# Expert-attention inputs, gates, routing rows and logits computed inside the two cross-attention layers, with four-way scores in both

## The diff under test

`expert_inputs` and `route` are gone. In layer 0 each step of the pipeline also normalises, turns, splits and stores the row finished four steps before, and makes the gate logits of the row five back; ACT and POOL split the first head's weights in the first steps and the last. In layer 1 each step also normalises, stores and turns the row four back and makes the router logits of the row five back. Mean and squares move there from DVE to ACT, and the variance to POOL. The new turned rows and logits use the free half of `psA`. Both pipelines have two more closing steps. The scores of layer 1 are issued for all four groups of heads together, as those of layer 0 were; the order of the pieces is new in both layers. The first FFN expert's weights are loaded and split at the start of `expert_ffn`, in four pieces through two staging tiles, ahead of its first matmul. Left out of the diff: `turn_rows`, which differs from `turn_inputs` only in its semaphore, and the bodies of the two functions that are gone.

```diff
-def cross_attention(nc, layer, X, mv, rstd, expo, const, xw, xb, bvo, mneg, ctxT_dram, keep):
+def cross_attention(nc, layer, X, mv, rstd, expo, const, xw, xb, bvo, mneg, ctxT_dram, keep, following):
...
-        BEHIND, AHEAD = 4, 2
+        BEHIND, AHEAD = 6, 2
...
+            def store(b, u):
+                sp.wait_ge(rows_ready, b + 1)
+                sp.dma_start(xn_dram[bass.ds(b * T + 1, T)], rows[u][:]).then_inc(rows_out[u], 16)
+                sp.dma_start(sum_dram[bass.ds(b * T + 1, T)], row(X, b)).then_inc(x_out, 16)
...
+            def store_inputs(b, u):
+                sp.wait_ge(xl_done, b + 1)
+                sp.dma_start(xs_dram[bass.ds(b, 1)].rearrange("o p l c t -> p (o l) c t"), xs[u][:].bitcast(F32)).then_inc(xs_out[u], 16)
...
+                if later(b, 4):
+                    pe.wait_ge(l_copied if masked else e_done, b - 3)
...
+            def logits(b, u):
+                pe.wait_ge(rT_ready, b + 1)
+                if not later(b, 1):
+                    pe.wait_ge(wr_in, 16)
+                for c in range(KC):
+                    ins = nc.tensor.matmul(psA[:, KC * T:KC * T + FE], rT[u][:, c, :], wr[:, c, :], start=(c == 0), stop=(c == KC - 1))
+                ins.then_inc(l_done, 1)
...
+            def turn_inputs(b, u):
+                pe.wait_ge(rows_ready, b + 1)
+                if later(b, 1):
+                    pe.wait_ge(e_done, b)
+                pe.wait_ge(oT_ready, min(b + 4, NB) if isinstance(b, int) else b + 4)
+                for c in range(KC):
+                    ins = nc.tensor.transpose(psA_h[:, KC + c, :], rows[u][:, c * P:(c + 1) * P], ident)
+                ins.then_inc(rows_turned, 1)
+            def select(b, u):
+                pe.wait_ge(xl_done, b + 1)
+                if not later(b, 1):
+                    pe.wait_ge(ws_done, 1)
+                k = 0
+                for px, pw in PARTS:
+                    for c in range(KC):
+                        ins = nc.tensor.matmul(psL, xs[u][:, px, c, :], ws[:, pw, c, :], start=(k == 0), stop=(k == len(PARTS) * KC - 1))
+                        k += 1
+                ins.then_inc(l_done, 1)
             def step(i, par):
-                do(turn, i, par, -1, 1)
-                do(turn_tokens, i, par, 1)
                 do(scores, i, par, 0, 0, NQ)
                 do(turn, i, par, -1, 0)
+                do(turn_tokens, i, par, 1)
+                do(select, i, par, -5)
+                do(turn, i, par, -1, 3)
+                do(keys, i, par, 1)
+                do(turn, i, par, -1, 2)
+                do(queries, i, par, 1)
+                do(heads, i, par, -1)
+                do(values, i, par, 1)
+                do(output, i, par, -1)
+                do(turn_inputs, i, par, -4)
+                do(turn, i, par, 0, 1)
+            def step_masked(i, par):
                 do(turn, i, par, -1, 3)
                 do(queries, i, par, 1)
+                do(logits, i, par, -5)
                 do(turn, i, par, -1, 2)
                 do(keys, i, par, 1)
                 do(heads, i, par, -1)
                 do(values, i, par, 1)
                 do(output, i, par, -1)
-            def step_masked(i, par):
-                do(turn_tokens, i, par, 1)
-                do(turn, i, par, -1, 1)
-                do(scores, i, par, 0, 2)
-                do(queries, i, par, 1)
-                do(turn, i, par, -1, 0)
-                do(turn, i, par, -1, 3)
-                do(turn, i, par, -1, 2)
-                do(keys, i, par, 1)
-                do(heads, i, par, -1)
-                do(values, i, par, 1)
-                do(output, i, par, -1)
-                do(scores, i, par, 1, 0)
+                do(turn, i, par, 0, 1)
+                do(turn_rows, i, par, -4)
+                do(turn_tokens, i, par, 2)
+                do(scores, i, par, 1, 0, NQ)
+                do(turn, i, par, 0, 0)
             steps(pe, step_masked if masked else step)
...
+                nc.scalar.activation(xs[u][:, 0], psA_h[:, KC:2 * KC, :], ACT.Copy).then_inc(x_copied, 1)
+                nc.scalar.activation(xf[u][:], psA_h[:, KC:2 * KC, :], ACT.Copy).then_inc(x_copied, 1)
+            def sigmoid_part(b, u):
+                act.wait_ge(l_done, b + 1)
+                if later(b, 2):
+                    act.wait_ge(g_done, b - 1)
+                nc.scalar.activation(ex[u][:], psL, ACT.Exp, scale=-1.0).then_inc(e_done, 1)
             def step(i, par):
-                do(copy_xT, i, par, 1)
+                if isinstance(i, int) and 2 <= i < 6:
+                    act.wait_ge(raw_in, 16)
+                    for g in (2 * i - 4, 2 * i - 3):
+                        nc.scalar.activation(W0[0][:, piece(g)], raw[:, piece(g)], ACT.Copy).then_inc(w0h_done, 1)
                 do(copy_pT, i, par, -1, 1)
                 do(exponentials, i, par, 0, 0)
+                do(sigmoid_part, i, par, -5)
+                do(copy_xT, i, par, 1)
+                do(exponentials, i, par, 0, 1)
                 do(copy_pT, i, par, -1, 3)
+                do(exponentials, i, par, 0, 2)
+                do(copy_oT, i, par, -1)
+                do(exponentials, i, par, 0, 3)
+                do(copy_q, i, par, 1)
+                do(parts, i, par, -4)
+            def mean_of(b, u):
+                act.wait_ge(x_added, b + 1)
+                nc.scalar.activation(mean[:, bass.ds(b, 1)], row(sums, b)[:, 0:1], ACT.Copy, scale=-1.0 / D).then_inc(mean_done, 1)
+            def square_of(b, u):
+                act.wait_ge(mean_done, b + 1)
+                if later(b, 1):
+                    act.wait_ge(sums_done, b)
+                nc.scalar.activation(spare[:], row(X, b), ACT.Square, bias=mean[:, bass.ds(b, 1)],
+                                     accum_out=row(sums, b)[:, 1:2]).then_inc(sums_done, 1)
+            def copy_rows(b, u):
+                act.wait_ge(rows_turned, b + 1)
+                if later(b, 2):
+                    act.wait_ge(l_done, b - 1)
+                nc.scalar.activation(rT[u][:], psA_h[:, KC:2 * KC, :], ACT.Copy).then_inc(rT_ready, 1)
+            def step_masked(i, par):
+                do(copy_pT, i, par, -1, 3)
+                do(exponentials, i, par, 0, 0)
                 do(exponentials, i, par, 0, 1)
                 do(exponentials, i, par, 0, 2)
                 do(copy_oT, i, par, -1)
                 do(copy_q, i, par, 1)
                 do(exponentials, i, par, 0, 3)
-            def step_masked(i, par):
-                do(copy_q, i, par, 0)
-                do(exponentials, i, par, -1, 3)
-                do(copy_xT, i, par, 1)
-                do(copy_pT, i, par, -1, 1)
-                do(exponentials, i, par, 0, 0)
-                do(copy_pT, i, par, -1, 0)
-                do(copy_pT, i, par, -1, 3)
-                do(exponentials, i, par, 0, 1)
-                do(exponentials, i, par, 0, 2)
-                do(copy_oT, i, par, -1)
+                do(mean_of, i, par, -2)
+                do(copy_pT, i, par, 0, 1)
+                do(copy_rows, i, par, -4)
+                do(square_of, i, par, -2)
+                do(copy_xT, i, par, 2)
+                do(copy_pT, i, par, 0, 0)
...
+            def low(b, u):
+                pool.wait_ge(x_copied, b * 2 + 2)
+                nc.gpsimd.tensor_tensor(xs[u][:, 1], xf[u][:], xs[u][:, 0].bitcast(F32), ALU.subtract).then_inc(xl_done, 1)
...
             def deviation(b, u):
                 r = rstd[:, bass.ds(b, 1)]
-                pool.wait_ge(mv_done, b + 1)
+                pool.wait_ge(sums_done if masked else mv_done, b + 1)
                 pool.sem_inc(taken, 1)
+                if masked:
+                    nc.gpsimd.tensor_tensor(row(mv, b)[:, 0:1], mean[:, bass.ds(b, 1)], minus[:], ALU.mult).then_inc(mv_done, 1)
+                    nc.gpsimd.tensor_tensor(row(mv, b)[:, 1:2], row(sums, b)[:, 1:2], share[:], ALU.mult).then_inc(mv_done, 1)
+                    pool.wait_ge(mv_done, b * 2 + 2)
+                    pool.sem_inc(taken, 1)
                 nc.gpsimd.tensor_tensor(r, row(mv, b)[:, 1:2], eps[:], ALU.add).then_inc(eps_added, 1)
                 pool.wait_ge(eps_added, b + 1)
                 pool.sem_inc(taken, 1)
...
+            def normalise_inputs(b, u):
+                dve.wait_ge(rstd_done, b + 1)
+                if later(b, 2):
+                    dve.wait_ge(rows_turned, b - 1)
+                nc.vector.tensor_scalar(rows[u][:], row(X, b), row(mv, b)[:, 0:1], rstd[:, bass.ds(b, 1)],
+                                        ALU.subtract, ALU.mult).then_inc(rows_ready, 1)
+            def one_more(b, u):
+                dve.wait_ge(e_done, b + 1)
+                nc.vector.tensor_scalar(row(gate, b), ex[u][:], 1.0, None, ALU.add).then_inc(g_done, 1)
             def step(i, par):
+                do(normalise, i, par, 1)
+                do(copy_v, i, par, 0)
+                do(add_output, i, par, -2)
                 do(reciprocal, i, par, -1, 3)
+                do(square_of, i, par, -3)
```

(172 more changed lines are left out.)

300 lines of the change are left out of this document (24 added, 276 removed).

## The program it belongs to

```python
x = x + xattn(layernorm(x), ctx)             # L0: 16 heads of 16, 32 blocks of 128 tokens, D = 256
x = x + switch_head(layernorm(x))            # 8 heads x 8 experts of V and O;
                                             # sigmoid gates from x @ sel_v_w.T and x @ sel_o_w.T, top 2
x = x + xattn(v=ctx, k=ctx, q=layernorm(x), mask)   # L1: the same shapes, with a mask on the scores
x = x + moe_ffn(layernorm(x))                # router logits x @ wr.T, top 2 of 8 experts, capacity,
                                             # gather rows, 256 -> 1024 -> gelu -> 256, scatter-add
```

## The kernel as it stood

| | |
|---|---|
| time, median of 3 (lowest to highest) | 3133.72 us (3132.6 to 3135.86) |
| profiled execution, its own time / its span | 3136.43 us / 3134.3 us |
| busy share PE / PEld / DVE / ACT / POOL | 93% / 79% / 72% / 55% / 47% |
| mean granted TensorE clock | 0.961 of full speed |
| DMA issues `ff_stage<-in_fw` | 28 of 512.0 KB, 4.2 us from issue to landing |

### Its profile

How to read it: one execution, slowest core, us unless ns; L and a number is a source line. 1 busy time by engine, 2 the same in 40 slices (tenths; PEclk the granted TensorE clock), 3 DMA queues, 4 the chain that set the end, 5 groups by cost and what they waited for, 6 DMA issues and landing times. The chain is left out here.

```text
span 3134.3 us, 70066 instructions
## 1 busy us (share of the span) xinstructions
PE 2922.7 (93%) x18532; PEld 2474.2 (79%) x18532; DVE 2249.0 (72%) x6266; ACT 1717.4 (55%) x6325; POOL 1470.1 (47%) x1836
## 2 busy tenths in 40 slices
PE   5999799999999999999999999997999858999995
PEld 4777678888888888888888888885777656999995
DVE  5888578777777787777777787775999755555562
ACT  4888544444444444444444444444888722666662
POOL 3666534444444443444444434444555512666674
PEclk9999689999999999999999999998999958999998
DMA  2000412112222221112222221122000031333333
GB/s 90 15 15 12 150 68 74 60 64 74 75 74 74 74 74 67 62 70 74 74 74 75 74 72 60 66 74 84 14 13 13 7 134 46 81 80 77 86 68 78
DMA packets 111216, 205.51 MB, mean 66 GB/s; under 512 B 10321, under 2 KB 41298, under 8 KB 110290
## 3 DMA queue, kind: packets, MB, share of 16 engines
q1 hardware_dynamic: 90690, 173.88, 16.3%
q0 software_dynamic: 15360, 20.98, 4.2%
q10 hardware_dynamic: 5008, 8.91, 0.9%
HBM read 138.72 MB, written 31.46 MB: 54 GB/s over the span
## 5 line engine op out<-in xcount | busy, mean ns | idle before, releaser
L1015 DVE SCALAR_TENSOR_TENSOR X<-ea_psE,ea_gn,X 128x256 f32<-128x256 f32 x1536 | 613.8, 477 | 66.3 <-PE ea_psE L1095 46.3
L929 POOL TENSOR_TENSOR raw<-raw 128x128 f32<-128x128 f32 x256 | 145.8, 570 | 672.4 <-DVE raw L995 672.4
L995 DVE SCALAR_TENSOR_TENSOR raw<-ea_psE,ea_G,raw 128x128 f32<-128x128 f32 x1536 | 441.0, 344 | 27.9 <-PE ea_psE L1067 25.3
L1067 PE MATMUL ea_psE<-W,xs 128*128 128x512 f32 x1536 | 410.0, 407 | 0.0
L1067 PE MATMUL ea_psE<-ea_W,xs 128*128 128x512 f32 x1536 | 407.7, 405 | 0.0
L266 ACT ACTIVATE x_pr<-x_psS,x_nm 128x128 f32<-128x128 f32 x1024 | 367.4, 411 | 58.4 <-DVE x_nm L389 58.4
L313 POOL TENSOR_TENSOR x_pr<-x_pr,x_rr 128x512 f32<-128x512 f32 x256 | 270.3, 1066 | 245.1 <-DVE x_rr L393 244.8
L1095 PE MATMUL ea_psE<-W,ea_cs 128*128 128x512 f32 x1536 | 379.8, 400 | 0.0
L1095 PE MATMUL ea_psE<-ea_W,ea_cs 128*128 128x512 f32 x1536 | 379.8, 400 | 0.0
L1095 PEld LDWEIGHTS ea_psE<-W,ea_cs 128*128 128x128 f32 x1536 | 281.0, 188 | 64.2
L1095 PEld LDWEIGHTS ea_psE<-ea_W,ea_cs 128*128 128x128 f32 x1536 | 281.0, 188 | 64.1
(11 more groups left out here) (197 smaller groups left out, 5883.6 us busy)
## 6 DMA issues: line engine op xcount, KB each, us to landing
xs<-xs_dram SPq DMA_DIRECT2D x66, 1024.0 KB, 5.7
ea_stage<-in_hw SPq DMA_DIRECT2D x64, 288.0 KB, 5.5
ea_W<-ea_split SPq DMA_DIRECT2D x64, 288.0 KB, 2.6
W<-ea_split SPq DMA_DIRECT2D x64, 288.0 KB, 2.6
ff_stage<-in_fw SPq DMA_DIRECT2D x28, 512.0 KB, 4.2
x_cT<-in_ctxT SPq DMA_DIRECT2D x64, 128.0 KB, 2.0
xs_dram<-ei_xs SPq DMA_DIRECT2D x32, 256.0 KB, 2.0
X<-in_x SPq DMA_DIRECT2D x4, 1024.0 KB, 12.0
```

The source lines that it names most:

```text
L929: nc.gpsimd.tensor_tensor(vv[b], va[b][0], va[b][1], ALU.add).then_inc(v_done, 1)
L995: ins = nc.vector.scalar_tensor_tensor(out=acc, in0=src, scalar=w, in1=acc, op0=ALU.mult, op1=ALU.add)
L1015: nc.vector.scalar_tensor_tensor(out=xb, in0=src, scalar=gn[:, b, 2 * j + e:2 * j + e + 1], in1=xb, op0=ALU.mult, op1=ALU.add).then_inc(ad ...
L1067: ins = nc.tensor.matmul(out, xs[u][:, b, px, c, :], W[s][pw][:, col:col + 512], start=(k == 0), stop=(k == len(PARTS) * KC - 1))
```

## Measured

New time over old: 0.9828, so faster.

The changed kernel takes 3079.77 us (3079.24 to 3080.43), against 3133.31 us before (the median now of four runs): a ratio of 0.9828, 95% interval 0.9814 to 0.9843, or about 54 us less. Its profiled execution took 3080.22 us, with a span of 3078.4 us.

What follows compares the result with a forecast made beforehand. The prediction took one row's chain in each cross-attention step as the bound. It summed 3134 - 53 - 42 + 27 + 6 = 3072 us, 8 times in 10 between 3030 and 3110, with 0.92 for faster by over 0.2%.

Steps and rivals of the forecast that it cites:

- 53 us would be freed at layer 0: Between layer 0's last work and the expert attention: of 67.7 us, 53 us go, after join, closing steps and weight pieces.
- 42 us at layer 1 and the FFN: Route stage of 57 us removed: closing steps give back 5, late FFN weights about 10, so 42 us are freed.
- the 10 us allowed: FFN start: its first matmul waits for 512 KB weight pieces and their splits, about 10 us more, an estimate.
- the 5 us allowed: End of layer 1: closing steps give back 5 us of the route stage's 57 us.
- 10 us were allowed for them and the weight pieces: Layer 0: two closing steps add about 6 us, weight pieces in the opening and closing steps about 4.
- one row's chain: Each cross-attention step: one row's chain bounds the kernel, with steps of 8.95 us in layer 0 and 9.9 in layer 1.
- the step at 9.8 us: Layer 0 with added work: PE reaches 9.1 us, its 0.7 us idle stays, so 27 us more over 32 rows.
- The work's own price: Layer 0: eight added matmuls for a row cost about 0.85 us of PE at full clock.
- four-way scores free 1.1 us of TensorE: Layer 1: four-way scores take 1.15 us of PE a row against 2.25; PE falls to about 8.6 with new work.
- a step of 10.1 us: Layer 1: ACT reaches 9.7 us and sets a step of about 10.1 us, 6 us more over 32 rows.
- ACT's new work, put at 1.3 us: Layer 1: ACT gains mean, squares and a copy, about 1.3 us a step.
- The way to the other side: Both layers: longer chains across shared PSUM stretch steps about 2 us instead of 0.5, ending at 3167 us; chance of slower 0.06.

## Looking back

### Why the prediction was right in its result and wrong about the steps

**Main cause of the measured outcome.** Two stages disappeared, and their work fitted into waits that the layers had anyway. With the same orders and the stages kept apart the kernel took 3162.3 us; with the work moved in it takes 3079.8 us. So moving the work in, with the FFN's first weights loaded late, saves 82.5 us. The traces of these two kernels show where: from the last heads of layer 0 to the expert attention 72.1 us became 23.5, and from the last heads of layer 1 to the FFN's first matmul 127.5 became 86.1, 90.0 us together, while the 31 measured steps of each layer grew by 3.5 us in all. The new orders, without it, cost 27 us (3162.3 against 3135.6 us beside it, ratio 1.0085, 1.0068 to 1.0101). The difference is the measured gain of 54 us, but for 2 us by which the medians of the kernel before differ (3133.3 and 3135.6).

**Bound and freed time.** The prediction said that the two stages run at half clock with most engines idle, and that 53 us would be freed at layer 0 and 42 us at layer 1 and the FFN. Layer 1's share came out, as two misses cancelled: from its last heads to the FFN's first matmul 127.4 us became 86.1, 41.3 us less. Inside it the FFN's late weights were cheaper than the 10 us allowed: from the FFN block's first weight load to its first matmul 9.5 us became 16.3, which is 6.8. The closing steps were dearer than the 5 us allowed: the last logits are copied 9.4 us after the last addition to X (2488.6 to 2498.0), where the layer before had closed 2.5 us after it. At layer 0 the net is 48.5 us less behind its last heads and 3.6 us more ahead of its first, so 44.9 us, 8 less than predicted. The mis-sized term is the closing steps: 10 us were allowed for them and the weight pieces. The last rows run one after another at 4.17 us each, and from the last addition to X (365.1) to the last gate (380.6) there are 15.5 us, where the layer before had closed 2.5 us after it. What the weight pieces cost was not measured by itself; of the 3.6 us at the start 2.9 are there with the new orders alone.

**Step of layer 0.** The prediction named one row's chain as the bound, but did not price it: it put the step at 9.8 us, since eight more matmuls bring TensorE from 8.3 to 9.1 us busy and its idle 0.7 us stays. The number held by luck (9.94 measured) and the reason failed. With four of the six gate matmuls left out (0.34 us of TensorE's time a row) the step was 9.95 us; with one ACT copy left out (0.20 us of ACT's), 9.90; with all the new work left out but the new order kept, 9.87. What sets it is mostly a ring of one row through the four banks of scores, which the keys and the output borrow: the keys wait for the exponentials in the first bank, and the next scores for the output in the third. The new order makes the keys, a turn and the queries after the first exponentials, where the queries and the turn had stood ahead. With those moved back, with the copies on ACT and VectorE that feed them, and nothing added, the step fell from 9.87 to 9.29 us. The 0.31 us above the 8.98 of the kernel before stay open. Engine totals were not irrelevant: with the added work in place the same moves gave only 0.28 us and left TensorE busy 97%, so total work is a second limit just below the ring. The work's own price was also a little mis-sized: between 100 and 300 us TensorE is busy 168.1 us without the work and 186.0 with it, which is 8.30 us of a step of 9.87 and 9.24 of one of 9.94, so 0.95 us a row and not 0.85.

An order can cost time with no work added: in the kernel with the orders alone TensorE is idle 1.1 us in each step ahead of the keys, though the queries stand behind them in its list. The Trainium skill, page "PSUM — Partial Sum Buffer", section "Engine vs sequencer instructions", says that ScalarE, VectorE and GpSimdE queues are strict FIFO and that matmuls start in program order. By that rule the queries behind the waiting keys cannot use the wait; the 1.1 us of the trace agree.

**Step of layer 1.** The prediction let four-way scores free 1.1 us of TensorE, and ACT, at 9.7 us busy, set a step of 10.1 us. Measured was 9.79, 0.05 less than before, so 6 us were charged that did not come. The mis-sized term is ACT's new work, put at 1.3 us: its busy time goes from 8.4 us of a step to 9.1, so it took 0.7. Without any routing work the step in the new order is 9.75 us, so that work fitted into 0.04 us a row. What made the room on TensorE are the four-way scores, and the predicted 1.1 us is right: with the new orders alone its busy time falls from 9.34 us a step to 8.22, and with the routing work it is 8.87. With the scores' 1.1 us on top it would be about 10.0 us, an estimate from these numbers and more than the whole step of 9.79. That the halves must go out as one list is not so: issued as two halves, one right behind the other, a row's scores take 1.23 us instead of 1.14, the kernel took 3076.5 us and the step 9.69 us. With the halves apart in the new order no kernel was run. What sets the 9.79 us was not settled either: ACT is busy 93% of it, and the keys wait 0.77 us a step for the exponentials.

**Not foreseen.** The expert attention, whose code did not change, lengthened the span by about 4.5 us, as the section on the hardware tells.

**The way to the other side** (steps longer by 2 us through longer chains across shared PSUM) was of the kind that acts in layer 0, a chain across shared banks, but another chain: the queries and a turn behind the first exponentials, at +0.96 us a row; in layer 1 nothing of it came.

Sum in the prediction's terms: -44.9 + 29.9 - 41.3 - 1.5, and +4.2 and -2.3 for the expert attention and the FFN, make -55.9 us; predicted were -53 + 27 - 42 + 6 = -62. The four predicted terms were off by 8, 3, 1 and 7.5 us, and partly cancelled.

### What to carry to other kernels

Work that runs as a stage of its own, at half clock and with engines idle, can be nearly free inside a pipelined loop that waits anyway: moving it saved 82.5 us here. But price the loop by its ring, not by its busiest engine: follow one row round through the semaphores and the in-order lists, and ask of every piece behind a wait whether it could stand ahead of it. Price a new order by itself, with no work added; here that one run told what neither engine's total could. And see in the trace that an edit changed the quantity it was meant to change: the two halves of scores, put back side by side, cost TensorE 0.1 us a row and not the 1.1 they had cost apart.

### What the runs showed of the hardware

TensorE was granted half its clock in both removed stages although it was busy 45.2 of 50 us in the middle of the first of them and 41.1 of 57 us in the second. The same six gate matmuls take 0.87 us in the middle of layer 0, at a granted clock of 1.00. In its close, where the stretch's mean is 0.58 and TensorE is busy 7.7 of 22 us, they take 0.89 us at 366.9 and 1.54 us from 370.4 on.

In layer 1, eight score matmuls on two of the four 32-row parts of TensorE took 1.13 us, and sixteen on all four took 1.15. Two lists of eight, one right behind the other, took 1.21 to 1.25 us together.

The normalisation of X on VectorE takes 1.22 us in layer 0 of the changed kernel (0.96 before), and in its fast instances 0.38:

```profile
L536 DVE TENSOR_SCALAR x_xn<-X,mv,rstd x64: 382/1194/1221, 31.3 to 2452.3; 128x256 f32 x48, 128x256 f32<-128x256 f32 x16
```

In the timeline a slow one starts at 204.07 us and ends at 205.29, with a GpSimd multiplication of 1.04 us starting at 204.10. The Trainium skill, page "SBUF — State Buffer", section "Who interferes with whom", says that VectorE and GpSimd share a pair of ports that one of them holds for a whole instruction; the trace fits, with an end 0.15 us behind GpSimd's, though VectorE's recorded start is the earlier by 0.03. It was not on the ring here.

The expert attention is 3.7 to 5.6 us longer in every kernel with the work moved in: from the first to the last `ea_psM<-raw` matmul 1733.0 us in the changed kernel against 1728.3 before, and 1728.8 in both kernels that had new orders but separate stages. In 1200 us of it in the changed kernel ACT starts late three times, with nothing that the profile names to wait for, and TensorE then waits for it, 3.7 us in all, where it had waited for nothing:

```profile
ACT raw L925 <- issue: 9.5, 3, 3.2
```

Why ACT is late there was not settled.
